# Causal masks of the row maxima: from a TensorE product to VectorE's maximum instruction

## The diff under test

In units of two groups the mask product goes, and with it the tables `sel`, `neg` and `neg_own`, their buffers and their loads. VectorE takes the maximum with mask once per group, two per unit instead of one plain maximum. Units of one group stay as they were. Two warming products ahead of the first "nat" step take another constant table of the same size.

```diff
-            sp.dma_start(sel_sb[:], sel).then_inc(masks_loaded, 16)
-            sp.dma_start(neg_sb[:], neg).then_inc(masks_loaded, 16)
...
-            sp.dma_start(neg_own_sb[:], neg_own).then_inc(layer2_loaded, 16)
...
-                units = natural_units(n, hf, j, pair)
-                for unit in units:
+                for unit in natural_units(n, hf, j, pair):
                     gs = unit[4]
                     q = gs[0] // 2
                     open_unit(unit, [("QT", n, q)] + last_keys)
-                    ins = nc.tensor.matmul(bank(unit)[:, 0:len(gs) * keys], QT[:, n % QRING, q, j * P:(j + 1) * P],
-                                     KT[:, layer, gs[0]:gs[-1] + 1, 0:keys], start=True, stop=len(gs) == 1)
-                    if len(gs) == 1:
-                        close_unit(ins, unit)
-                for unit in units:
-                    if len(unit[4]) == 1:
-                        continue
-                    count = len(unit[4])
-                    dst = bank(unit)[:, 0:count * keys].rearrange("q (g k) -> q g k", g=count)
-                    close_unit(nc.tensor.matmul(dst[:, :, keys - diagonal:keys], sel_sb[:], minus[:, 0:count, :],
-                                                start=False, stop=True), unit)
+                    close_unit(nc.tensor.matmul(bank(unit)[:, 0:len(gs) * keys], QT[:, n % QRING, q, j * P:(j + 1) * P],
+                                                KT[:, layer, gs[0]:gs[-1] + 1, 0:keys], start=True, stop=True), unit)
...
-                        keep_warm(WARM_MAXIMA, sel_sb[:], sel_sb[:].unsqueeze(1).to_broadcast([P, BANK // P, P]))
+                        keep_warm(WARM_MAXIMA, later_sb[:], later_sb[:].unsqueeze(1).to_broadcast([P, BANK // P, P]))
...
-                e, keys = gs[0] % 2, keys_of(n, j)
-                if len(gs) == 1:
-                    seen = seen_own_sb if own_tile(n) else seen_sb
-                    drained(nc.vector.tensor_tensor_reduce(
-                        bank(unit)[:, 0:keys], bank(unit)[:, 0:keys], seen[:, BANK - keys:BANK], 1.0, MASKED, ALU.add, ALU.max,
-                        rowmax[:, hf, e, gs[0] % GH // 2, j:j + 1]), unit)
-                    return
-                drained(nc.vector.tensor_reduce(
-                    rowmax[:, hf, e:e + len(gs), gs[0] % GH // 2, j],
-                    bank(unit)[:, 0:len(gs) * keys].rearrange("p (g k) -> p g k", g=len(gs)), AX_X, ALU.max), unit)
+                keys, seen = keys_of(n, j), seen_own_sb if own_tile(n) else seen_sb
+                for place, g in enumerate(gs):
+                    columns = bank(unit)[:, place * keys:(place + 1) * keys]
+                    ins = nc.vector.tensor_tensor_reduce(columns, columns, seen[:, BANK - keys:BANK], 1.0, MASKED, ALU.add, ALU.max,
+                                                         rowmax[:, hf, g % 2, g % GH // 2, j:j + 1])
+                drained(ins, unit)
```

More of the change, by code:

```diff
@@ L278, in wait_drained, with program @@
     eng.wait_ge(work_drained[BANK_OF[unit]], USE_OF[unit] + 1)
-def program(nc, x, w1, b1, w2, wd, bd, wf, bf, cores_t, bw_t, cos, sin, cosk, sink, ident, sel, neg, neg_own,
+def program(nc, x, w1, b1, w2, wd, bd, wf, bf, cores_t, bw_t, cos, sin, cosk, sink, ident,
             eye, later, later_own, tail, tail_own, out):
@@ L309, in program @@
         ident_r = sb("ident_r", [P, P], F32R)
-        sel_sb = sb("sel_sb", [P, P], BF16)
-        neg_sb = sb("neg_sb", [P, 2, QB], BF16)
-        neg_own_sb = sb("neg_own_sb", [P, 2, SHARE * QB], BF16)
         eye_sb = sb("eye_sb", [P, SLOT], BF16)
@@ L609, in _ @@
                     if at[0] == 0:
-                        pool.wait_ge(layer2_loaded, 16 * 5)
+                        pool.wait_ge(layer2_loaded, 16 * 4)
                     sine_keys(*at)
@@ L847, in natural @@
             def natural(n, hf, j, pair):
-                keys, diagonal, layer = keys_of(n, j), key_step(n), layer_of(n)
-                minus = neg_own_sb if own_tile(n) else neg_sb
+                keys, layer = keys_of(n, j), layer_of(n)
                 last_keys = [("KT2", t) for t in range(key_tiles(n))][-SHARE:] if own_tile(n) else [("KT", n, hf)]
-                units = natural_units(n, hf, j, pair)
-                for unit in units:
+                for unit in natural_units(n, hf, j, pair):
                     gs = unit[4]
@@ L942, in _ @@
                     if at == [0, 0, 0, 0]:
-                        pe.wait_ge(masks_loaded, 16 * 5)
+                        pe.wait_ge(masks_loaded, 16 * 3)
                     if at[:2] == [0, 0]:
-                        keep_warm(WARM_MAXIMA, sel_sb[:], sel_sb[:].unsqueeze(1).to_broadcast([P, BANK // P, P]))
+                        keep_warm(WARM_MAXIMA, later_sb[:], later_sb[:].unsqueeze(1).to_broadcast([P, BANK // P, P]))
                     natural(*at)
@@ L997, in _ @@
                     if t == 0:
-                        pe.wait_ge(layer2_loaded, 16 * 5)
+                        pe.wait_ge(layer2_loaded, 16 * 4)
                     turn(step, columns(xn[:, 0, t % 2, :]))
@@ L1204, in _ @@
                         dve.wait_ge(seen_set, 2)
-                        dve.wait_ge(masks_loaded, 16 * 5)
+                        dve.wait_ge(masks_loaded, 16 * 3)
                     cosine[tuple(at)] = drain_qkv(*at)
@@ L1243, in _ @@
                     if at[0] == 0:
-                        dve.wait_ge(layer2_loaded, 16 * 5)
+                        dve.wait_ge(layer2_loaded, 16 * 4)
                     cosine["keys", at[0]] = cosine_keys(*at)
@@ L1278, in constants @@
     keys_seen, keys_seen_own = token[:QB], token[:SHARE * QB]
-    eye_heads = np.tile(np.eye(QB, dtype=np.float32), (1, QPG))
     def natural_mask(key, query):
-        return np.broadcast_to(masked(key[None, None, :], query[:, None, None]), (len(query), 2, len(key)))
+        return np.tile(masked(key[None, :], query[:, None]), (QPG, 1))
     def later_mask(key, query):
@@ L1291, in constants @@
         "ident": np.eye(P, dtype=np.float32),
-        "sel": padded(eye_heads).astype(bf16),
-        "neg": padded(natural_mask(keys_seen, query)).astype(bf16),
-        "neg_own": padded(natural_mask(keys_seen_own, query_own)).astype(bf16),
         "eye": padded(np.eye(SLOT, dtype=np.float32)).astype(bf16),
@@ L1297, in constants @@
         "later_own": padded(later_mask(keys_seen_own, query_own)).astype(bf16),
-        "tail": np.tile(natural_mask(keys_seen, query)[:, 0], (QPG, 1)).astype(bf16),
-        "tail_own": np.tile(natural_mask(keys_seen_own, query_own)[:, 0], (QPG, 1)).astype(bf16),
+        "tail": natural_mask(keys_seen, query).astype(bf16),
+        "tail_own": natural_mask(keys_seen_own, query_own).astype(bf16),
     }
```

## What the kernel has to compute

```python
x = x + attn_a(layernorm(x), w_qkv, b_qkv, w_dense, b_dense)   # 4 x 512 x 512
x = x + ffn(layernorm(x), W_base, b_base, A_w, B_w, router_w, cores)
x = x + attn_b(layernorm(x), Wq, Wk, Wv, Wo)
x = x + ffn(layernorm(x), W_base, b_base, A_w, B_w, router_w, cores)

# in attn_a and attn_b
scores = jnp.einsum('bqhd,bkhd->bhqk', q, k) * scale
scores = jnp.where(causal, scores, jnp.finfo(scores.dtype).min)
probs = jax.nn.softmax(scores, axis=-1)
ctx = jnp.einsum('bhqk,bkhd->bqhd', probs, v)
```

## Where the time went without the edit

| engine | busy us | share of the span | instructions |
|---|---|---|---|
| TensorE (PE) | 236.7 | 94% | 1746 |
| VectorE (DVE) | 177.1 | 70% | 470 |
| ScalarE (ACT) | 140.1 | 56% | 413 |
| GpSimd (POOL) | 74.8 | 30% | 88 |

### Profiler output for the unedited kernel

The page is one execution under the profiler, slowest core; times in us unless marked ns, Lnnn a source line. Parts: engine busy times, 40 slices in busy tenths (PEclk is TensorE's granted clock), DMA queues, the critical chain, the costliest instruction groups (busy, mean ns, idle before and its releaser), DMA issues.

```text
span 252.0 us, 4870 instructions; the slowest of 8 cores (249.6 to 252.0 us)
## 1 busy us (share of the span) xinstructions
PE 236.7 (94%) x1746; PEld 163.1 (65%) x1746; DVE 177.1 (70%) x470; ACT 140.1 (56%) x413; POOL 74.8 (30%) x88
## 2 busy tenths in 40 slices
PE   7199989999999899999999999999999999999994
PEld 4198766676667457665658469797775654555772
DVE  1987889999887999789235745578869786152551
ACT  2323756758846667748544864344494758574110
POOL 3744827333033600403062512343310033020020
PEclk9999999999999999999999999999999999999999
DMA  5983001300220020010020200000020000000011
GB/s 128 280 200 111 4 1 48 128 1 4 87 65 3 0 68 0 5 62 0 4 83 4 81 24 3 0 21 23 0 87 3 1 4 0 1 3 0 0 43 43
DMA packets 7255, 10.22 MB, mean 41 GB/s; under 512 B 2400, under 2 KB 3760, under 8 KB 7232
## 3 DMA queue, kind: packets, MB, share of 16 engines
q1 hardware_dynamic: 7232, 9.92, 13.4%
HBM read 8.77 MB, written 0.52 MB: 37 GB/s over the span
## 4 chain that ended last, share of the span: by engine, by line
PE 77%; DVE 11%; issue 5%; POOL 3%; DMA 1%; ACT 1%; DVEq 0%; POOLq 0%; ACTq 0%
PE ctx_ps L910 13%; PE scores L888 13%; PE work L857 11%; PE work L787 10%; PE work L804 8%; PE work L810 7%; PE work L806 7%; PE scores L893 4%; DVE xn L1038 4%; DVE rowmax L1111 2%; PE scores L917 2%; DVE roped L1065 2%; PE work L992 1%; DMA x_sb<-in_x 1%; POOL rstd L534 1%
## 5 line engine op out<-in xcount | busy, mean ns | idle before, releaser
L687 ACT ACTIVATE probs<-scores 64x128 f32<-64x128 f32 (+5 forms) x256 | 74.8, 357 | 36.6 <-PE scores L888 18.4
L888 PE MATMUL scores<-QT,KT 128*128 128x512 f32 (+1 forms) x128 | 50.7, 432 | 0.0
L857 PE MATMUL work<-KT,QT 128*128 128x384 f32 (+11 forms) x144 | 42.2, 378 | 0.2
L1107 DVE CUSTOM_DVE_ANT_0 work<-work,seen_sb 128x288 f32<-128x288 f32 (+7 forms) x64 | 34.9, 601 | 2.5 <-PE work L857 2.4
L910 PE MATMUL ctx_ps<-probs,V 64*32 64x128 f32 (+5 forms) x512 | 35.6, 375 | 1.1 <-DVE ctxT L1121 1.1
L857 PEld LDWEIGHTS work<-KT,QT 128*128 128x128 f32 x144 | 23.8, 188 | 12.1 <-issue 6.9
L888 PEld LDWEIGHTS scores<-QT,KT 128*128 128x128 f32 x128 | 23.1, 188 | 10.6 <-ACT probs L687 5.5
L534 POOL TENSOR_TENSOR rstd<-veps,neghalf 128x1 f32<-128x1 f32 x14 | 8.8, 631 | 51.5 <-DVE veps L1028 51.5
L553 POOL TENSOR_TENSOR rot<-qk,sin_sb 128x160 f32<-128x160 f32 (+1 forms) x24 | 15.2, 653 | 22.7 <-DVE qk L1053 14.6
L804 PE MATMUL work<-w_hi,xT_hi 128*128 128x384 f32 (+1 forms) x64 | 20.7, 340 | 0.8 <-ACT xT_hi L623 0.7
L1111 DVE TENSOR_REDUCE rowmax<-work 128x2 f32<-128x128 f32 (+7 forms) x48 | 20.0, 460 | 1.8 <-PE work L866 1.4
(11 more groups left out here) (115 smaller groups left out, 438.6 us busy)
## 6 DMA issues: line engine op xcount, KB each, us to landing
stage<-in_w SPq DMA_DIRECT2D x6, 384.0 KB, 3.4
stage<-in_wd SPq DMA_DIRECT2D x4, 512.0 KB, 3.7
stage<-in_wf SPq DMA_DIRECT2D x2, 536.0 KB, 4.0
x_sb<-in_x SPq DMA_DIRECT2D x4, 256.0 KB, 5.7
probs<-in_w SPq DMA_DIRECT2D x2, 384.0 KB, 8.6
x_own<-x_sb SPq DMA_DIRECT2D x4, 128.0 KB, 2.5
out_x<-x_own SPq DMA_DIRECT2D x2, 256.0 KB, 2.1
b_sb<-in_b SPq DMA_DIRECT2D x1, 384.0 KB, 8.0
```

The lines of the kernel that those rows point to most:

```text
L687: ins = nc.scalar.activation(probs[0:rows, s % RING, lo:hi], scores[0:rows, s % SCORE_BANKS, lo:hi], ACT.Exp)
L857: ins = nc.tensor.matmul(bank(unit)[:, 0:len(gs) * keys], QT[:, n % QRING, q, j * P:(j + 1) * P], KT[:, layer, gs[0]:gs[-1] + 1, 0:keys], ...
L888: ins = nc.tensor.matmul(scores[:, s % SCORE_BANKS, lo:hi], KT[:, layer, g, i * P:(i + 1) * P], QT[:, n % QRING, g // 2, lo:hi], start=Tru ...
L1107: drained(nc.vector.tensor_tensor_reduce(bank(unit)[:, 0:keys], bank(unit)[:, 0:keys], seen[:, BANK - keys:BANK], 1.0, MASKED, ALU.add, AL ...
```

## On the chip

Slower: a run takes 1.2% more time than it did.

| | before | after |
|---|---|---|
| runs, us | 254.43, 254.53, 265.23, 267.68 | 257.36, 258.17, 268.15, 269.15 |
| profiled execution, us | 254.36 | 257.36 |
| span of the slowest core, us | 252.0 | 255.5 |
| span of the median core, us | 250.95 | 253.35 |
| mean granted TensorE clock, by core | 0.986 to 1.000 | 0.971 to 0.986 |

The ratio is 1.0118 of before, with a 95% interval of 1.006 to 1.0177. The two upper runs of each column are left out of it: in those after, two cores of one die ran at a granted clock of only 0.88 to 0.90. The same kernel run a second time took 257.76 us, 1.0119 of before (1.0094 to 1.0144). The change made the kernel slower by 1.2%, 3.0 us.

What follows compares the result with a forecast made beforehand. VectorE and TensorE were taken as full in turn. Nearly 3 us for layer 1, minus 0.4 us of products, plus 0.4 us in tile 4 made plus 3 us: 257.5 us, between 254.6 and 260.6 us.

Steps and rivals of the forecast that it cites:

- The sum of 3 us: Whole kernel: layer 1's lateness less the products' gain, plus 0.4 us in tile 4, gives plus 3 us, 1.2%.
- A wide unit costs VectorE 0.19 us more, a narrow one 0.12 us: Tiles 0, 1 and 4: two maxima with mask, 0.76 us, replace one 0.57 us reduction per wide unit; narrow ones estimated likewise.
- Layer 1 becomes late by nearly 3 us: Some eleven units between 37 and 53 us add 2.1 us, tile 0 about 0.8 us; products take off 0.4 us.
- The products give back 0.4 us in layer 1: Of about 2 us of mask products removed from TensorE, 0.4 us comes back in layer 1.
- in tile 4 cost and gain leave 0.4 us: Tile 4: 3 us added to VectorE and the products given back about cancel, at plus 0.4 us.
- The way to end not slower: Four banks let TensorE run past late maxima, so only its 2 us come back: 252.6 us; within 2% 0.80.

## Review

### Why the sum came out and two of its steps did not

The main cause of the 3.0 us is the work added to VectorE, where it had little room and TensorE waits for its maxima: some 1.7 us of lateness on every core, and with it falls of TensorE's clock on some. With the mask products kept and only VectorE's maxima exchanged, the kernel was 1.49% slower than before; with only the products taken away it was 0.34% faster; the whole change was 1.18% slower. The sum of 3 us was met, but by luck: two errors cancel. Lateness is here by how much later than before the same VectorE instruction starts, counted from a norm ahead of the first row maximum.

1. *A wide unit costs VectorE 0.19 us more, a narrow one 0.12 us.* Nearly. From start to start, a reduction over 512 columns took 0.60 us before and two maxima with mask over 256 columns 0.76 us after, 0.16 us more; over 64 columns 0.14 us became twice 0.117 us, 0.09 us more. The 0.57 us that the prediction took for the reduction was a quarter of a merged row, "x4", which held two reductions of 512 and two of 320 columns.

2. *Layer 1 becomes late by nearly 3 us, less 0.4 us given back by the products, since VectorE is on the path from 37 to 53 us.* This step failed. In place of some 2.6 us, the lateness behind tile 1's maxima was 1.3 us on cores with an undisturbed clock. The prediction counted VectorE's 2.27, 1.55 and 1.63 us instructions (a norm, a query split, a rotary sum) as work, though the same norm took 0.61 us one row tile earlier. They were waits for GpSimd, and as VectorE arrived later they shrank by 0.29, 0.30 and 0.52 us: 1.1 us of the added work was hidden in them. For the norm this is shown directly: with 0.83 us of spare work ahead of it in the kernel before, it took 1.40 us and nothing behind it was late; with the same work behind it, everything was late by 0.82 us. That the other two are the same wait was not tested alone, but in all eight traces the split ended 0.28 to 0.29 us and the sum 0.34 to 0.35 us behind a GpSimd instruction, whatever their length. The Trainium skill, page "SBUF — State Buffer", section "Who interferes with whom", says that a VectorE `tensor_scalar` in a two-port mode and a GpSimd instruction exclude each other for a whole instruction, that a VectorE instruction with two inputs in SBUF contends with a GpSimd instruction that reads SBUF, and that a reduction never contends. The traces agree, though they do not show the mode: the norm ended 0.28 us behind GpSimd in each of them, and the spare reduction took 0.94 us in the middle of GpSimd's 2.4 us as well as outside it. The wait did not hide all, because GpSimd's instruction beside the norm came 0.67 us later itself. Much of the remainder went into time in which VectorE had stood idle, such as 0.65 us ahead of a split at 36 us: up to the end of tile 1's maxima its idle time fell from 2.3 to 0.5 us on the undisturbed cores.

3. *The products give back 0.4 us in layer 1, and in tile 4 cost and gain leave 0.4 us.* Right in size. With the products alone gone, tile 1's maxima ended 0.42 to 0.49 us early and tile 4 gave another 0.19 us. In the changed kernel tile 4 added 0.4 to 0.5 us; with the products kept and the maxima changed it added 0.6 to 0.8 us, so the 3 us that the prediction counted there were not cancelled by products: in the changed kernel VectorE's idle time there fell by 1.5 to 1.9 us on the undisturbed cores.

4. *No term for TensorE's clock.* This was missing. Cores whose granted clock stayed at its upper level (2.4 GHz) ended only 1.62 to 1.75 us late, which is 0.7%. The remaining 1.3 us of the 3.0 us are put down, by subtraction, to falls to the lower level (1.2 GHz) for 3.4 us on the cores that end last: those from 133 us on cost 1.2 to 1.6 us each, those at 32 to 37 us 0.2 to 0.7 us. The core that ended last, 4.53 us late, had two of them, at 135 and at 179.5 us. On the trace of before no core had one between 20 and 240 us; after, five of eight had, and when the kernel was run again all eight had. Kernels with plain maxima had a few too (2, 3 and 5 in a trace of eight cores), at other places. The falls of the changed kernel came when the maxima changed with the products kept, and none came at these two places (32 to 37 us, 133 to 137 us) when only the products went; so they belong to VectorE's half. What starts them stays open. Those at 32 to 37 us come just behind 0.79 us and 0.4 us in which TensorE waited for row maxima, which were 0.6 us and nothing of that size before, but a third warming product ahead of each of tile 0's first steps only moved the wait. Those at 133 to 137 us come behind products of 24 columns that were there before as well, at the same place in the order, and without a wait of TensorE that the trace shows.

5. *The way to end not slower, four banks letting TensorE run past the late maxima.* It did not happen: even on cores without a fall the lateness of tile 1 was still 1.16 us at 125 us, and 1.27 us or more just ahead of tile 4's. TensorE was all but full from 60 to 158 us before (57.9 of 59 us, then 39 of 39 us), so there was little idle time in which to catch up.

### What to carry to other kernels

Before adding work to a full engine, look for instructions on it that take longer than their twins of the same shape: the excess may be a wait, here for GpSimd. In this case 0.83 us of work placed ahead of it was free, while the same work behind it made all that followed 0.82 us late. A row that merges several shapes must be split by form before its mean is used as a price. And in a kernel where TensorE is full, compare the granted clock by core and stretch before and after: lateness that appears where nothing was changed may be the clock, and the slowest of eight cores collects it.

### What the runs showed of the hardware beyond that

The granted clock fell to 0.5 for 3.4 us in the midst of work in which TensorE is shown busy without a gap (5.00 of 5.00 us on core 0 at 132 to 137 us, the same as on core 3, where it stayed at 1.00), and on only some of the cores that run the same instructions. In that fall products over 512 columns started every 0.43 us instead of 0.23 us.

In these two traces, which of VectorE and GpSimd waited went by which started first. A later norm on core 4, before and then after:

```profile
136.05 1.93 DVE L1038 TENSOR_SCALAR xn<-x_sb,mv,rstd 128x512 f32<-128x512 f32 x1 [0.28 <-issue]
135.84 1.86 POOL L577 TENSOR_TENSOR w_lo<-stage,w_hi 128x768 fp32r<-128x768 f32 x1 [6.86 <-ACT w_hi L634]
```

```profile
136.44 0.55 DVE L1021 TENSOR_SCALAR xn<-x_sb,mv,rstd 128x512 f32<-128x512 f32 x1
136.58 2.13 POOL L571 TENSOR_TENSOR w_lo<-stage,w_hi 128x768 fp32r<-128x768 f32 x1 [6.83 <-ACT w_hi L628]
```

Started 0.21 us behind GpSimd, the norm took 1.93 us; started 0.14 us ahead, it took 0.55 us, and GpSimd's instruction 2.13 us instead of 1.86 us.
